# Cross-attention with residual add: another lead-in for the key projection, row-blocked weight loads, a longer warm-up of transposes, one group fewer reloaded by rows

## The edit

The weights are loaded so that a partition holds rows p, p+128, ... (four rows of 2 KB each) instead of four neighbouring rows. wk is loaded in two pieces: its first 128 rows ahead of the context, the rest behind it. A turned block of wk or wq then covers 128 outputs for all of the contraction, so the keys are built group by group (`key_chunk`). The order of jobs and banks follows. The warm-up is 24 transposes of the identity in place of 9 matmuls of zeros, and the memset of zeros is gone. `BY_ROWS` covers 12 groups in place of 13, and groups 12 and 13 change places in `SECOND_ORDER`.

```diff
-    WARM_UP, KEEP_UP = 9, 16
+    WARM_UP, KEEP_UP = 24, 16
-    BY_ROWS = range(FRESH, FRESH + 13)
+    BY_ROWS = range(FRESH, FRESH + 12)
-    SECOND_ORDER = (1, 3, 0, 5, 2, 7, 9, 4, 11, 6, 8, 10, 12, 13, 15, 14)
+    SECOND_ORDER = (1, 3, 0, 5, 2, 7, 9, 4, 11, 6, 8, 10, 13, 12, 15, 14)
-        JOBS = [("ctx_t", 0, 1), ("ctx_t", 1, 2), ("ctx_t", 2, 3), ("ctx_t", 3, 4), ("wk_t", 0, 0), ("wk_t", 1, 6),
-                ("wk_t", 2, 5), ("wk_t", 3, 7), ("wq_t", 0, 0), ("wq_t", 1, 6), ("wq_t", 2, 5), ("wq_t", 3, 7),
-                ("x0_t", 0, 0), ("k_t", 0, 1), ("k_t", 1, 2), ("k_t", 2, 3), ("k_t", 3, 4), ("wv_t", 0, 6),
-                ("q", 0, 5), ("wv_t", 1, 1), ("q_t", 0, 7), ("wv_t", 2, 0), ("x0_t", 1, 4), ("wv_t", 3, 2),
+        JOBS = [("wk_t", 0, 0), ("ctx_t", 0, 1), ("ctx_t", 1, 2), ("ctx_t", 2, 3), ("ctx_t", 3, 4), ("wk_t", 1, 6),
+                ("k_t", 0, 5), ("wk_t", 2, 0), ("wq_t", 0, 1), ("k_t", 1, 7), ("wk_t", 3, 3), ("wq_t", 1, 4),
+                ("wq_t", 2, 6), ("k_t", 2, 2), ("wq_t", 3, 7), ("x0_t", 0, 0), ("k_t", 3, 5), ("wv_t", 0, 3),
+                ("q", 0, 1), ("wv_t", 1, 6), ("q_t", 0, 7), ("wv_t", 2, 0), ("x0_t", 1, 4), ("wv_t", 3, 2),
...
+            wq_rows = wq.rearrange("(t p) d -> p t d", p=P)
+            wk_rows = wk.rearrange("(t p) d -> p t d", p=P)
+            sp.dma_start(wk_raw[:, 0, :], wk_rows[:, 0, :]).then_inc(wk_first_loaded, 16)
             sp.dma_start(ctx_raw[:, :, :], ctx[0].rearrange("(p t) d -> p t d", p=P)).then_inc(ctx_loaded, 16)
-            sp.dma_start(wk_raw[:, :, :], wk.rearrange("(p t) d -> p t d", p=P)).then_inc(wk_loaded, 16)
-            sp.dma_start(wq_raw[:, :, :], wq.rearrange("(p t) d -> p t d", p=P)).then_inc(wq_loaded, 16)
+            sp.dma_start(wk_raw[:, 1:, :], wk_rows[:, 1:, :]).then_inc(wk_rest_loaded, 16)
+            sp.dma_start(wq_raw[:, :, :], wq_rows).then_inc(wq_loaded, 16)
             sp.dma_start(slots[:, 0, 0, :, :], x_rows[:, 0, 0, :, :]).then_inc(x0_loaded, 16)
-            sp.dma_start(wv_raw[:, :, :], wv.rearrange("(p t) d -> p t d", p=P)).then_inc(wv_loaded, 16)
+            sp.dma_start(wv_raw[:, :, :], wv.rearrange("(t p) d -> p t d", p=P)).then_inc(wv_loaded, 16)
...
+            def key_chunk(g, c):
+                if c == 0:
+                    bank_free("k_t", g)
+                    emptied(pe, "wk_t", g)
+                if g == 0:
+                    emptied(pe, "ctx_t", c)
+                for a, b in PASSES:
                     last = mm(job_bank("k_t", g), wk_t[:, c, a, g * P:(g + 1) * P], ctx_t[:, c, b, :],
-                              start=((c, a, b) == (0, HI, HI)), stop=((c, a, b) == (C - 1, LO, HI)))
-                    if (c, a, b) == (C - 1, LO, HI):
-                        last.then_inc(bank_filled, 1)
+                              start=(c == 0 and (a, b) == PASSES[0]), stop=(c == C - 1 and (a, b) == PASSES[-1]))
+                if c == C - 1:
+                    last.then_inc(bank_filled, 1)
...
-            pe.wait_ge(zeros_ready, 1)
+            pe.wait_ge(ident_ready, 2)
             for _ in range(WARM_UP):
-                mm(bank[:, 7, 0:P], att_t[:, 0, :], att_t[:, 0, :], start=True, stop=True)
-            pe.wait_ge(ident_ready, 2)
+                nc.tensor.transpose(bank[:, 7, 0:P], ident[:, :], ident[:, :])
+            pe.wait_ge(wk_first_loaded, 16)
+            turn("wk_t", 0)
             pe.wait_ge(ctx_loaded, 16)
             for c in range(C):
                 turn("ctx_t", c)
-            pe.wait_ge(wk_loaded, 16)
-            turn("wk_t", 0)
+            key_chunk(0, 0)
+            key_chunk(0, 1)
+            pe.wait_ge(wk_rest_loaded, 16)
             turn("wk_t", 1)
-            turn("wk_t", 2)
-            keys(0, HI, HI)
-            keys(0, HI, LO)
-            turn("wk_t", 3)
-            keys(0, LO, HI)
-            keys(1, HI, HI)
+            key_chunk(0, 2)
+            key_chunk(0, 3)
+            key_chunk(1, 0)
+            key_chunk(1, 1)
+            turn("wk_t", 2)
             pe.wait_ge(wq_loaded, 16)
             turn("wq_t", 0)
-            keys(1, HI, LO)
-            keys(1, LO, HI)
+            key_chunk(1, 2)
+            key_chunk(1, 3)
+            key_chunk(2, 0)
+            turn("wk_t", 3)
+            key_chunk(2, 1)
             turn("wq_t", 1)
...
```

More of the change, by code:

```diff
@@ L109, in cross_attention_add @@
         att_t_ps = bank[:, ATT_T_BANK, :].rearrange("p (g n) -> p g n", g=HG)
-        x0_loaded, wq_loaded, wk_loaded, ctx_loaded, wv_loaded = (
-            sem(n) for n in ("x0_loaded", "wq_loaded", "wk_loaded", "ctx_loaded", "wv_loaded"))
+        x0_loaded, wq_loaded, ctx_loaded, wv_loaded = (
+            sem(n) for n in ("x0_loaded", "wq_loaded", "ctx_loaded", "wv_loaded"))
+        wk_first_loaded, wk_rest_loaded = sem("wk_first_loaded"), sem("wk_rest_loaded")
         loaded = [[sem(f"loaded{J}_{g}") for g in range(GROUPS)] for J in range(T // ROWS)]
@@ L118, in cross_attention_add @@
         half_values_done = sem("half_values_done")
-        ident_ready, zeros_ready = sem("ident_ready"), sem("zeros_ready")
+        ident_ready = sem("ident_ready")
         bank_filled, dve_evacuated, act_evacuated = sem("bank_filled"), sem("dve_evacuated"), sem("act_evacuated")
@@ L152, in dest @@
             if what == "wq_t":
-                return wq_t[:, i, :]
+                return wq_t[:, :, i * P:(i + 1) * P]
             if what == "wk_t":
-                return wk_t[:, i, half, :]
+                return wk_t[:, :, half, i * P:(i + 1) * P]
             return {"ctx_t": ctx_t, "wv_t": wv_t, "k_t": k_t}[what][:, i, half, :]
@@ L352, in turn @@
                 for m in range(C):
-                    to = ps[:, m::T] if what in ("wq_t", "wk_t", "wv_t") else ps[:, m * P:(m + 1) * P]
                     if what == "x0_t":
@@ L357, in turn @@
                         raw = q_raw[:, m * P:(m + 1) * P]
+                    elif what in ("wq_t", "wk_t"):
+                        raw = raws[what][:, i, m * P:(m + 1) * P]
                     else:
                         raw = raws[what][:, m, i * P:(i + 1) * P]
-                    last = nc.tensor.transpose(to, raw, ident[:, :])
+                    last = nc.tensor.transpose(ps[:, m * P:(m + 1) * P], raw, ident[:, :])
                 last.then_inc(bank_filled, 1)
@@ L532, in _ @@
                 turn("ctx_t", c)
-            pe.wait_ge(wk_loaded, 16)
-            turn("wk_t", 0)
+            key_chunk(0, 0)
+            key_chunk(0, 1)
+            pe.wait_ge(wk_rest_loaded, 16)
             turn("wk_t", 1)
+            key_chunk(0, 2)
+            key_chunk(0, 3)
+            key_chunk(1, 0)
+            key_chunk(1, 1)
             turn("wk_t", 2)
-            keys(0, HI, HI)
-            keys(0, HI, LO)
-            turn("wk_t", 3)
-            keys(0, LO, HI)
-            keys(1, HI, HI)
             pe.wait_ge(wq_loaded, 16)
             turn("wq_t", 0)
-            keys(1, HI, LO)
-            keys(1, LO, HI)
+            key_chunk(1, 2)
[3 more added lines that the diff above has]
+            key_chunk(2, 1)
             turn("wq_t", 1)
-            keys(2, HI, HI)
-            keys(2, HI, LO)
+            key_chunk(2, 2)
             turn("wq_t", 2)
-            keys(2, LO, HI)
+            key_chunk(2, 3)
+            key_chunk(3, 0)
             turn("wq_t", 3)
-            keys(3, HI, HI)
+            key_chunk(3, 1)
             pe.wait_ge(x0_loaded, 16)
             turn("x0_t", 0)
-            keys(3, HI, LO)
-            keys(3, LO, HI)
+            key_chunk(3, 2)
+            key_chunk(3, 3)
             query_chunk(0, 0)
@@ L811, in heads @@
                     head_max(j + 1, 3)
-            nc.vector.memset(att_t[:, 0, :], 0.0).then_inc(zeros_ready, 1)
             for what, i, _ in JOBS[:number["wv_t", C - 1] + 1]:
```

## The computation

```python
q = (tgt @ Wq.T).reshape(B, N, NH, dk).transpose(0, 2, 1, 3)      # NH = 16, dk = 32
k = (memory @ Wk.T).reshape(B, N, NH, dk).transpose(0, 2, 1, 3)
v = (memory @ Wv.T).reshape(B, N, NH, dk).transpose(0, 2, 1, 3)
scores = jnp.einsum('bhqd,bhkd->bhqk', q, k) * scale
probs = jax.nn.softmax(scores, axis=-1)
att = jnp.einsum('bhqk,bhkd->bhqd', probs, v)
att = att.transpose(0, 2, 1, 3).reshape(B, N, D)
return tgt + att[0]
```

## Where the time went without the edit

| what | value |
|---|---|
| median of 3 runs | 185.44 us |
| profiled execution, its own time | 185.44 us |
| its span | 183.6 us |
| TensorE busy | 132.0 us (72%) |
| VectorE busy | 102.1 us (56%) |
| ScalarE busy | 96.8 us (53%) |
| GpSimd busy | 77.8 us (42%) |
| moved by DMA | 71.52 MB, mean 390 GB/s |
| DMA queue of the loads and stores | 100.7% of 16 engines' span |

### Its profile

How to read it: one execution, slowest core, us unless ns; L and a number is a source line. 1 busy time by engine, 2 the same in 40 slices (tenths; PEclk the granted TensorE clock), 3 DMA queues, 4 the chain that set the end, 5 groups by cost and what they waited for, 6 DMA issues and landing times.

```text
span 183.6 us, 3361 instructions
## 1 busy us (share of the span) xinstructions
PE 132.0 (72%) x1234; PEld 92.4 (50%) x1234; DVE 102.1 (56%) x164; ACT 96.8 (53%) x225; POOL 77.8 (42%) x41
## 2 busy tenths in 40 slices
PE   7899999999989998998987998899887000000000
PEld 7688858677656675556765556566564000000000
DVE  0460065634759399934499677685541999920000
ACT  2532456468768469867898668797974000000000
POOL 1000000000039299600039999259995899900000
PEclk9999999999999999999999999999999855555555
DMA  5999999999999999999999999999999899999997
GB/s 211 421 417 415 404 410 412 409 408 408 399 406 350 383 367 309 367 395 403 407 402 404 406 384 401 404 407 407 404 405 407 344 402 397 378 398 403 409 407 317
DMA packets 30272, 71.52 MB, mean 390 GB/s; under 512 B 1840, under 2 KB 7984, under 8 KB 29744
## 3 DMA queue, kind: packets, MB, share of 16 engines
q1 hardware_dynamic: 30256, 71.31, 100.7%
HBM read 37.75 MB, written 33.55 MB: 388 GB/s over the span
## 4 chain that ended last, share of the span: by engine, by line
PE 52%; DVE 13%; ACT 11%; issue 6%; DMA 4%; DVEq 1%; SPq 0%; ACTq 0%
PE bank L438 13%; PE bank L416 8%; PE bank L369 7%; PE bank L449 7%; ACT probs L642 6%; PE bank L392 6%; PE bank L403 6%; DVE slots L779 5%; PE bank L360 4%; ACT probs_t L651 4%; DMA wk_raw<-in_L_xattn_Wk_dram 4%; DVE neg_max L723 3%; DVE slots L769 3%; PE bank L621 1%; DVEq L68 1%
## 5 line engine op out<-in xcount | busy, mean ns | idle before, releaser
L316 POOL TENSOR_TENSOR slots<-slots,att_rows 128x512 f32<-128x512 f32 (+1 forms) x23 | 40.5, 1795 | 73.8 <-DVE att_rows L749 73.8
L723 DVE TENSOR_REDUCE neg_max<-bank 128x1 f32<-128x512 f32 x64 | 41.6, 682 | 19.2 <-PE bank L416 18.8
L642 ACT ACTIVATE probs<-bank,neg_max 128x512 f32<-128x512 f32 x64 | 44.6, 698 | 10.8 <-DVE neg_max L723 10.3
L438 PE MATMUL bank<-ident,probs 128*128 128x128 f32 x256 | 40.7, 283 | 6.1 <-ACT probs L642 5.8
L651 ACT COPY probs_t<-bank 128x512 f32<-128x512 f32 x62 | 36.4, 590 | 12.5 <-PE bank L438 8.1
L438 PEld LDWEIGHTS bank<-ident,probs 128*128 128x128 f32 x256 | 27.8, 140 | 24.5 <-ACT probs L642 17.7
L416 PE MATMUL bank<-k_t,q_t 32*128 32x512 f32 x192 | 24.4, 427 | 0.1
L325 POOL TENSOR_TENSOR slots<-slots,att_rows 128x1024 f32<-128x1024 f32 x8 | 18.6, 2369 | 5.7 <-DVE att_rows L749 5.7
L333 POOL TENSOR_TENSOR slots<-slots,att_rows 128x2048 f32<-128x2048 f32 x4 | 18.0, 4524 | 3.0 <-DVE att_rows L749 3.0
L762 DVE TENSOR_TENSOR slots<-slots,bank 128x512 f32<-128x512 f32 (+1 forms) x21 | 18.5, 907 | 0.0
L449 PE MATMUL bank<-probs_t,v 128*32 128x128 f32 x496 | 17.3, 276 | 1.4 <-ACT probs_t L651 1.3
(11 more groups left out here) (47 smaller groups left out, 94.3 us busy)
## 6 DMA issues: line engine op xcount, KB each, us to landing
slots<-in_x_dram SPq DMA_DIRECT2D x17, 1024.0 KB, 17.3
slots<-in_x_dram SPq DMA_DIRECT2D x30, 512.0 KB, 10.3
out_dram<-slots SPq DMA_DIRECT2D x28, 512.0 KB, 9.6
out_dram<-slots SPq DMA_DIRECT2D x12, 1024.0 KB, 12.4
out_dram<-slots SPq DMA_DIRECT2D x24, 256.0 KB, 6.2
ctx_raw<-in_ctx_dram SPq DMA_DIRECT2D x1, 1024.0 KB, 4.9
wk_raw<-in_L_xattn_Wk_dram SPq DMA_DIRECT2D x1, 1024.0 KB, 6.9
wq_raw<-in_L_xattn_Wq_dram SPq DMA_DIRECT2D x1, 1024.0 KB, 8.9
```

The lines of the kernel that those rows point to most:

```text
L316: nc.gpsimd.tensor_tensor(xs, xs, a.unsqueeze(1).to_broadcast([P, BPS, a.shape[1]]), ALU.add).then_inc(added[g], 1)
L438: last = nc.tensor.transpose(bank[:, PT_BANK + h % 2, t * P:(t + 1) * P], probs[:, h % 2, t * P:(t + 1) * P], ident[:, :])
L642: nc.scalar.activation(probs[:, h % 2, :], bank[:, h % S_BANKS, :], ACT.Exp, bias=neg_max[:, h:h + 1], scale=1.0, accum_out=row_sum[:, h:h ...
L723: nc.vector.tensor_reduce(neg_max[:, h:h + 1], bank[:, h % S_BANKS, :], AX_X, ALU.max, negate=True).then_inc(max_ready, 1)
```

## On the chip

The kernel now needs 0.54% more time.

The changed kernel takes 186.71 us, median of 8 runs (185.73 to 187.29), against 185.44 us before (185.13 to 185.50). The ratio on record is 1.0054, 95% interval 1.0033 to 1.0077. With the profiled one and six others the record has 15 executions of the changed kernel, from 185.45 to 187.29 us with a median of 186.38, so the loss is about 1 us, and the 1.27 us between the two medians of eight is its upper side. The forecast was 185.5 us; the kernel is slower, and its eight runs spread over 1.6 us where before they spread over 0.4.

A forecast was written before the change was run, and what follows sets the result against it. Bound twice, by nearly always busy DMA engines and a TensorE-led compute chain from the first loads to the last adds. Keys 0.15 us later, summed as 185.44 + 0.1, gave 185.5 us, range 184.8 to 186.3.

The forecast's parts named there:

- when the warm-up ends: Start of TensorE's work: some 15 of 24 transposes slow, the rest fast, ending at about 6.2 to 6.4 us.
- The size of a slow transpose: In the warm-up: 0.234 us each, from 18 old warm-up records in 4.21 us, against 0.12 later.
- The rival that came true: TensorE slow through all 24 transposes, to 7.1 us, and the first turns: about 186.4 us; any slower result had 0.34.
- The sum for a quick execution: Lead-in: context done at 8.75, then 14.7 of turns and key matmuls, about 0.2 extra: keys end at 23.65 us.
- The chain and the tail: Up to the last adds: a later compute chain costs its whole delay; an earlier one gains at most 0.7 us plus dips.
- The 2 KB rows: Weight loads in 2 KB instead of 8 KB rows: perhaps 0.2 us of queue time, taken up by idle near the end.
- The reload order: Second loads: group 14 reloaded whole and groups 12 and 13 swapped move bytes and remove none.

## Review

### Why the prediction was wrong

**The main cause.** The kernel is slower because the longer warm-up is a fixed amount of queued work on TensorE that, when the clock rises late, ends after the first data has landed; from there the delay runs down the compute chain to the end. By the rise of the clock is meant the moment, once at the start of every execution, at which TensorE's pace doubles: 128x128 transposes start 0.215 us apart before it and 0.11 us apart after it. Shortening the warm-up of the changed kernel from 24 to 16 transposes alone brought it from 186.71 to 185.73 us (ratio to before 1.0009, interval 0.9990 to 1.0027, in place of 1.0054). The old warm-up of 9 matmuls gave 185.76 us, and 13 matmuls, at the slow pace about as long as 24 transposes, gave 186.29 us (ratio 1.0056). So it is the length, not the kind of instruction.

**The step that failed: when the warm-up ends.** The prediction took some 15 of the 24 transposes at 0.234 us and the rest at half of that, and put the end at 6.2 to 6.4 us, with the landing of the context. That took one moment of the clock's rise for a constant. The moment changes from execution to execution: by the pace of TensorE's instructions it was near 4.5 us in the profile of the changed kernel, near 6.7 us with 16 transposes, and near 7.2 us when the kernel before had the new warm-up, with the warm-up started at 1.52 us in all three. The 24 transposes took 4.28 us in the first, to 5.80 us, and 5.38 us in the last, to 6.90 us. The Trainium skill, page "TensorE: Matmul & The Clock Gate", section "Part 1: The HAM clock gate", says that the activity window is free-running and does not start anew with the kernel, so that the moment of the rise depends on where in it the first matmul lands. A rise that moves between executions agrees with that; the page gives the variation as 500 ns to either side, the three traces lie 2.7 us apart, and the measurement decides. Its Part 4 says that transposes do not bring the fast clock; the traces differ, since the pace rose at 4.5 us in the middle of 24 transposes with nothing else before them, and the measurement decides.

**The size of a slow transpose was off too.** The 0.234 us came from dividing 4.21 us by 18, with the run-out of the last instruction in it. Where all 24 were slow, they started 0.215 us apart and ended at 6.90 us, and not at 7.1. This worked against the prediction: the true warm-up is shorter than it reckoned.

**The eight profiles in one table** (us). The keys' end and the last adds move together, 120.1 to 120.2 us apart in every one.

| kernel | clock rises | context turned from | keys end | last adds | own time |
|---|---|---|---|---|---|
| before (9 matmuls) | 5.9 | 5.77 | 23.50 | 143.63 | 185.44 |
| before, 24 transposes | 7.2 | 6.69 | 24.17 | 144.33 | 186.10 |
| before, weights in 2 KB rows | 4.9 | 5.79 | 24.13 | 144.27 | 186.06 |
| changed (24 transposes) | 4.5 | 6.13 | 23.54 | 143.66 | 185.45 |
| changed, old reload order | 5.3 | 6.46 | 23.85 | 143.97 | 185.82 |
| changed, 16 transposes | 6.7 | 6.12 | 23.68 | 143.83 | 185.70 |
| changed, 9 matmuls | 4.8 | 6.14 | 23.47 | 143.59 | 185.66 |
| changed, 13 matmuls | 5.8 | 6.76 | 24.20 | 144.33 | 186.03 |

The rise is read from the pace; for the weights in 2 KB rows, where it fell into a wait, from the fall of the granted clock at 144.9 us, which came 139.9 to 140.0 us behind the rise in the other traces.

**Why most executions of the changed kernel took longer than the profiled one.** In the profile the clock rose early, but the mean granted clock of each execution tells how late the clock rose, since after TensorE's last work it falls to 0.50 the later, the later it rose. The six executions with a mean of 0.892 to 0.895 took 185.45 to 185.91 us, the nine with 0.896 to 0.899 took 186.34 to 187.29 us. With 16 transposes the means went from 0.893 to 0.900 and all ten times stayed between 185.29 and 186.07 us. An estimate of the size: four executions at 186.74 to 186.87 us have a span and a mean (0.898) that put the fall at 147.2 to 147.3 us and so the rise at 7.2 to 7.4 us. By then 24 warm-up transposes and most of the four of the first weight block have run slowly; 28 x 0.215 = 6.0 us from 1.52 us is 7.5 us, 1.4 us behind the 6.13 us of the quick profile, which makes 186.9 us. For the slowest, 187.29 us, the same reckoning puts the rise at 8.1 us, so that some transposes of the context were slow as well.

**The rival that came true.** The prediction named as its strongest way to a slower time a TensorE at its slow rate through all 24 transposes, to 7.1 us, with a total of 186.4 us. That is the mechanism that the runs showed, and nearly the size. It was taken for an exception, and it is a frequent case: 5 of the 8 runs, and 7 of all 15 executions, were at 186.6 us or above.

**Why the kernel before did not show it.** Its 9 matmuls took 4.21 us, all at the slow rate, and ended at 5.26 us, half a microsecond ahead of the context; after the context it waited another 0.37 us for wk. These waits took up the variation (185.13 to 185.50 us): in 31 of 33 further executions it took 185.27 to 185.89 us, with means of the granted clock from 0.892 to 0.900. The other two took 187.16 and 186.94 us, both at 0.888, lower than any other; what happened there stays open. The change removed both waits and filled the time with warm-up. With the 24 transposes alone the kernel before lost its waits and spread from 185.22 to 186.31 us.

**The sum for a quick execution came out by luck.** The keys were forecast to end at 23.65 us, and ended at 23.54; a quick execution then takes 185.45 us, against the 185.5 forecast. But the context was forecast turned at 8.75 us and was done at 8.10, since the context landed near 6.1 us and not 6.3 and the warm-up ended at 5.80 us. From there to the keys' end it took 15.4 us in place of 14.9. Of that, 0.22 us is a wait of the first key matmul for VectorE's low half of the context, a wait that the prediction put at nothing; the rest lies in small gaps. The two errors cancelled.

**The chain and the tail.** The prediction said that a later compute chain costs its whole delay. This held: in all eight profiles, whatever was changed, the span ended 39.9 to 40.2 us after the last adds had begun (183.6 - 143.63 before, 183.6 - 143.66 after, 184.2 - 144.33 with the new warm-up alone). The other half, that idle time of the DMA engines near the end takes up slower loads, fits the quick execution: loads at 381 GB/s in place of 418 from 2.5 to 15 us, the DMA share from 144 to 146 us at 0.92 in place of 0.65, and the same time.

**The 2 KB rows were under-priced.** The prediction gave the weight loads in 2 KB rows 0.2 us of queue time, absorbed by idle. Alone, in the order of work of before, they cost 0.7 us (186.16 us, ratio 1.0039), not through the tail but because the compute chain waits there for the whole of wk, and that came 0.63 us later. In the changed kernel most of this is hidden, since TensorE starts on the first quarter of wk; with the old warm-up and the 2 KB rows it took 185.76 us.

**The reload order** was forecast to remove nothing, and no difference could be measured (186.31 us with the old order, ratio 1.0043, an interval that overlaps that of the changed kernel).

**What stays open.** The changed kernel with the old warm-up took 185.76 us, but its ten runs spread from 185.16 to 186.41 us, and they do not follow the clock (186.28 us at a mean of 0.892, 185.71 us at 0.899); what spreads them is not known. Its interval includes 1, so the rest of the change shows neither gain nor loss together. The gain that the new order of the keys brings by itself, at equal loads and warm-up, was not isolated from the split load of wk that it rests on. No warm-up shorter than these was run, so where the best length lies is not shown.

### What to carry to other kernels

A warm-up should end ahead of the first data even if all of it runs at the slow rate: count its instructions at the slow pace, here 0.215 us for a 128x128 transpose of float32, and not at the mean of one lucky trace. Every further instruction in it is work in front of the real work, and idle time at the end of a warm-up is what absorbs a late clock. When a change makes the runs of a kernel spread, one trace can be of the wrong run: compare the spread and the own time of the profiled run with the median before reading it, and set the times of all executions beside their mean granted clocks.

### What the hardware showed that was not expected

- The moment at which TensorE's pace doubles moved over 2.7 us between executions (about 4.5 to 7.2 us) with the same kind of work from the same start of 1.52 us on, while the granted clock read 1.00 on both sides of it.
- The fall of the granted clock to 0.50 after the last work moved with it: at 144.4 us where the rise was at 4.5, at 147.1 us where it was at 7.2, though TensorE's last work ended at 142.3 and 143.0 us.
- Loads of 2 KB rows beside 8 KB ones: 380 GB/s in place of 418 from 2.5 to 15 us, with the DMA engines as busy (share 1.01 and 1.00).
